# Starting the sums of bands 2 to 7 from a bank that ScalarE has written

## The edit

`mean_bank` is a new float32 tile in SBUF of 128 x 3 x 130: GpSimd fills it with 2^-98 at the start, and VectorE writes 2^-98 times the mean row of `Wh` into the first 128 columns of each of its three parts during band 0. While bands 1 to 6 run, `take_sums` gets one more ScalarE instruction behind its sixteen: it waits until the last of them is done and then copies `mean_bank` into the three banks just read. The bands that use these banks next, 2 to 7, begin with `start=False` and so add to what stands there, and leave out `add_mean`. Bands 0 and 1 are as before.

```diff
@@ -88,6 +88,7 @@
         ones = sb("ones", [P, P])
         tiny = sb("tiny", [P, P], BF16)
         mean_rows = sb("mean_rows", [P, BANK_TILES, FE], BF16)
+        mean_bank = sb("mean_bank", [P, BANK_TILES, FE])
         piece = sb("piece", [P, 3, F], BF16)
         rest = sb("rest", [P, 2, F])
         wext = sb("wext", [P, FE])
@@ -148,6 +149,7 @@
         xt_ready, ht_ready = sem("xt_ready"), sem("ht_ready")
         wh_done, d_ready, wh_ready = sem("wh_done"), sem("d_ready"), sem("wh_ready")
         hmean_ready, mwh_done, mean_rows_ready = sem("hmean_ready"), sem("mwh_done"), sem("mean_rows_ready")
+        mean_bank_ready, sums_read = sem("mean_bank_ready"), sem("sums_read")
 
         z_ready, z_turned, r_ready, rt_ready = sem("z_ready"), sem("z_turned"), sem("r_ready"), sem("rt_ready")
         first_gates, first_half = sem("first_gates"), sem("first_half")
@@ -297,6 +299,7 @@
             nc.gpsimd.memset(ones[:, :], 1.0).then_inc(consts, 1)
             nc.gpsimd.memset(tiny[:, :], TINY).then_inc(consts, 1)
             nc.gpsimd.memset(mean_rows[:, :, :], 0.0).then_inc(consts, 1)
+            nc.gpsimd.memset(mean_bank[:, :, :], TINY).then_inc(mean_bank_ready, 1)
 
             def normalise(n, odd):
                 row = [P, GROUP, F]
@@ -472,7 +475,14 @@
                     act.wait_ge(rt_ready, 1)
                     act.dma_start(r_rows, rt[0:NT, :]).then_inc(r_stored, 16)
 
-                def take_sums(band, half):
+                def start_sums(half):
+                    act.wait_ge(mean_bank_ready, 2)
+                    return nc.scalar.activation(
+                        acc[half].rearrange("p b t f -> p b (t f)"),
+                        mean_bank[:, :, :].rearrange("p t f -> p (t f)").unsqueeze(1).to_broadcast([P, 3, BANK_TILES * FE]),
+                        ACT.Copy)
+
+                def take_sums(band, half, start):
                     act.wait_ge(rden_ready, band + 1)
                     if not isinstance(band, int) or band >= 1:
                         act.wait_ge(out_ready, band)
@@ -481,6 +491,10 @@
                         by = rden[:, half, t // BANK_TILES, t % BANK_TILES:t % BANK_TILES + 1]
                         nc.scalar.activation(hbuf[:, rows], columns, ACT.Copy, scale=by)
                         ins = nc.scalar.activation(ebuf[:, rows], columns, ACT.Exp, scale=by)
+                    if start:
+                        ins.then_inc(sums_read, 1)
+                        act.wait_ge(sums_read, band + 1)
+                        ins = start_sums(half)
                     ins.then_inc(sums_taken, 1)
 
                 def first_words():
@@ -562,7 +576,7 @@
                         if u + RAW_SLOTS < UNITS or not last:
                             load_next(band, u)
                         if u == 6:
-                            take_sums(band - 1, 1 - half)
+                            take_sums(band - 1, 1 - half, not last)
 
                 first_band()
                 band_of_gates(1, 1)
@@ -718,6 +732,9 @@
 
                     dve.wait_ge(mwh_done, 1)
                     link(nc.vector.tensor_copy(mean_wh[:, :], ps[:, 7, 0:F]))
+                    dve.wait_ge(mean_bank_ready, 1)
+                    nc.vector.tensor_scalar(mean_bank[:, :, 0:F], mean_wh[:, :].unsqueeze(1).to_broadcast([P, BANK_TILES, F]),
+                                            TINY, None, ALU.mult).then_inc(mean_bank_ready, 1)
                     link(nc.vector.tensor_copy(piece[:, 0, :], mean_wh[:, :]))
                     link(nc.vector.tensor_tensor(rest[:, 0, :], mean_wh[:, :], piece[:, 0, :], ALU.subtract))
                     link(nc.vector.tensor_copy(piece[:, 1, :], rest[:, 0, :]))
@@ -1068,7 +1085,7 @@
 
                 def chunk_of_products(band, chunk, half, start=False, stop=False):
                     for u in range(STEPS):
-                        if stop and u == STEPS - 1:
+                        if stop and u == STEPS - 1 and isinstance(band, int) and band == 1:
                             add_mean(half)
                         multiply(band, chunk, u, half, start and u == 0, stop and u == STEPS - 1)
 
@@ -1132,9 +1149,10 @@
                             multiply(0, c, u, 0, False, last)
 
                 def band_of_products(band, half):
-                    if not isinstance(band, int) or band > 1:
+                    first = isinstance(band, int) and band == 1
+                    if not first:
                         pe.wait_ge(sums_taken, band - 1)
-                    chunk_of_products(band, 0, half, start=True)
+                    chunk_of_products(band, 0, half, start=first)
                     with pe.Fori(1, CHUNKS - 1) as chunk:
                         chunk_of_products(band, chunk, half)
                     chunk_of_products(band, CHUNKS - 1, half, stop=True)
```

## What the kernel has to compute

```python
def reference(x, adj, W, a):
    h = jnp.maximum(_layernorm(x, axis=-1), 0.0)
    Wh = h @ W                                      # 8192 x 128
    s1, s2 = Wh @ a[:128, 0], Wh @ a[128:, 0]
    e = leaky_relu(s1[:, None] + s2[None, :], negative_slope=0.2)
    attention = softmax(where(adj > 0, e, -9e15), axis=1)
    return x + elu(attention @ Wh)
```

## The kernel as it stood

| what | value |
|---|---|
| time, median of 3 runs | 978.71 us (978.19 to 981.23) |
| span of the profiled execution | 979.1 us |
| PE (TensorE matmul) busy | 952.1 us, 97%, 8448 instructions |
| DVE (VectorE) busy | 844.5 us, 86% |
| ACT (ScalarE) busy | 528.7 us, 54% |
| POOL (GpSimd) busy | 60.8 us, 6% |
| idle of PE before the products of line 1056, whole run | 1.1 us |
| idle of DVE before line 762, whole run | 107.2 us, of it 105.5 us ended by PE |
| chain of waits: share of PE, of line 1056 alone | 91%, 90% |
| TensorE clock granted | 9 tenths or more of full speed in 39 of 40 slices |

### Its profile

How to read it: one execution, slowest core, us unless ns; L and a number is a source line. 1 busy time by engine, 2 the same in 40 slices (tenths; PEclk the granted TensorE clock), 3 DMA queues, 4 the chain that set the end, 5 groups by cost and what they waited for, 6 DMA issues and landing times.

```text
span 979.1 us, 21343 instructions
## 1 busy us (share of the span) xinstructions
PE 952.1 (97%) x8448; PEld 947.5 (97%) x8448; DVE 844.5 (86%) x841; ACT 528.7 (54%) x358; POOL 60.8 (6%) x140
## 2 busy tenths in 40 slices
PE   4899999999999999999999999999999999999996
PEld 3899999999999999999999999999999999999995
DVE  4999889898888988898888988889888988889885
ACT  3778755655456545465446554564544654465520
POOL 3755200000000000000000000000000000000000
PEclk9999999999999999999999999999999999999998
DMA  9999999999999999999999999999999999999700
GB/s 250 315 344 339 327 248 288 335 275 355 331 301 266 307 336 305 278 280 337 325 289 284 273 352 297 301 267 310 330 313 276 267 335 326 290 287 283 224 1 24
DMA packets 276945, 280.73 MB, mean 287 GB/s; under 512 B 9696, under 2 KB 272032, under 8 KB 276896
## 3 DMA queue, kind: packets, MB, share of 16 engines
q1 hardware_dynamic: 140176, 143.48, 53.2%
q10 hardware_dynamic: 136720, 136.63, 50.1%
HBM read 275.84 MB, written 4.23 MB: 286 GB/s over the span
## 4 chain that ended last, share of the span: by engine, by line
PE 91%; DMA 3%; DVE 2%; POOL 1%; issue 1%; ACT 1%; SPq 1%; ACTq 0%; POOLq 0%
PE ps L1056 90%; DMA raw<-in_adj 3%; PE ps L1028 1%; PE ps L1065 0%; PE ps L1018 0%; DVE weights L756 0%; POOL big L305 0%; SPq L187 0%; POOL big L306 0%; DVE big L738 0%; DVE wh L695 0%; DVE big L881 0%; SPq L196 0%; POOL root L331 0%; ACT big L409 0%
## 5 line engine op out<-in xcount | busy, mean ns | idle before, releaser
L1056 PE MATMUL ps<-wh,weights 128*128 (+1 forms) x8064 | 905.0, 275 | 1.1 <-DVE weights L762 1.1
L1056 PEld LDWEIGHTS ps<-wh,weights 128*128 128x128 f32 x8064 | 903.1, 192 | 1.8 <-issue 1.2
L762 DVE SCALAR_TENSOR_TENSOR weights<-big,beta 128x1024 f32<-128x1024 f32 x504 | 636.2, 1274 | 107.2 <-PE ps L1056 105.5
L455 ACT ACTIVATE gate<-raw 128x4096 uint8<-128x4096 int32 x127 | 460.2, 3624 | 361.1 <-DVE big L738 317.0
L738 DVE STREAM_TRANSPOSE big<-gate 128x1024 int32<-128x1024 int32 x128 | 158.5, 1238 | 1.7 <-ACT gate L455 1.7
L482 ACT ACTIVATE big<-ps,rden 128x128 f32<-128x128 f32 x56 | 23.1, 412 | 15.2 <-issue 15.2
L483 ACT ACTIVATE big<-ps,rden 128x128 f32<-128x128 f32 x56 | 23.5, 419 | 0.0
L1079 PE MATMUL ps<-wh,weights 128*128 128x129 f32 x128 | 16.8, 287 | 2.9 <-ACT big L417 2.5
L578 ACT ACTIVATE big<-big 128x512 f32<-128x512 f32 x2 | 1.3, 630 | 33.7 <-DVE big L881 33.7
L1079 PEld LDWEIGHTS ps<-wh,weights 128*128 128x128 f32 x128 | 15.8, 201 | 3.5 <-issue 2.7
L1028 PE MATMUL ps<-wext,big 128*128 128x130 f32 x128 | 17.7, 295 | 0.4 <-issue 0.4
(11 more groups left out here) (98 smaller groups left out, 141.4 us busy)
## 6 DMA issues: line engine op xcount, KB each, us to landing
raw<-in_adj ACTq DMA_DIRECT2D x256, 512.0 KB, 11.1
raw<-in_adj SPq DMA_DIRECT2D x256, 512.0 KB, 11.4
out_x<-obuf SPq DMA_DIRECT2D x28, 128.0 KB, 10.6
big<-r_rows SPq DMA_DIRECT2D x6, 512.0 KB, 14.1
xs<-in_x ACTq DMA_DIRECT2D x16, 128.0 KB, 9.0
xs<-in_x SPq DMA_DIRECT2D x16, 128.0 KB, 10.5
out_x<-obuf SPq DMA_DIRECT2D x4, 64.0 KB, 1.7
out_x<-obuf ACTq DMA_DIRECT2D x4, 64.0 KB, 1.9
```

The source lines that it names most:

```text
L455: nc.scalar.activation(gate[:, u % GATE_SLOTS, :, :], raw[:, u % RAW_SLOTS, :, :], ACT.Sign)\
L762: nc.vector.scalar_tensor_tensor(weights[:, v % WT_SLOTS, :], rbc[:, half, :], beta[:, bass.ds(jt, 1)], turned_bytes[:, chunk, v // QUAD, ...
L1056: ins = nc.tensor.matmul(acc[half][:, t // BANK_TILES, t % BANK_TILES, 0:FD], weights[:, u % WT_SLOTS, t * P:(t + 1) * P], moving, start=s ...
```

## Measured

The edit hardly moved the run time (-0.33%).

| | before | after |
|---|---|---|
| median of 10 runs each | 980.45 us (978.15 to 981.32) | 976.11 us (975.26 to 978.65) |
| ratio | | 0.9967, interval 0.9958 to 0.9976 |
| span of the profiled execution | 979.1 us | 974.1 us |

By the measured ratio the kernel became 0.33% faster, with an interval of 0.24% to 0.42%. That is about 3.2 us. The two medians lie 4.3 us apart, which alone would make a ratio of 0.9956, and the spans 5.0 us, so the first thing to find is what in those differences is the change.

The account below looks back on a forecast made before the run. The prediction took TensorE to bound the kernel from band 1 on; 978.71 us less 2.94 us for the removed products, with nothing added for the copy, gave 975.8 us, range 974.8 to 977.1 us.

Parts of the forecast that it names:

- TensorE bounds the kernel and the products come straight off: TensorE from band 1 on: no gaps, so dropping three mean products in six bands saves 6 x 0.49 = 2.94 us.
- More likely within 0.3% than faster by more: Whole kernel: chances 0.51 for within 0.3%, 0.45 for faster by over 0.3%, 0.04 for slower by over 0.3%.
- Gate 7 had no room, so VectorE will wait 1.4 us: ScalarE behind the sums: the copy delays gate 7, ending at 425.31 us; VectorE's transpose at 425.09 us waits some 1.4 us.
- the second defence: VectorE's tiles ahead of TensorE: 3.0 us left at the worst tile, 1.6 us after the delay, so TensorE should not notice.
- the way to the other side that the prediction called strongest: ScalarE and loads delayed 4 us or more: TensorE starves about 1 us in each of six bands, 981.8 us; slower chance 0.04.
- GpSimd's fill and VectorE's row in band 0 fall where there is room: At the start and in band 0: about 0.4 us added on GpSimd and VectorE falls where there is room.

## Looking back

### Why the prediction was right in its sum and wrong in two of its steps

**TensorE bounds the kernel and the products come straight off: right.** The prediction took the 0.49 us of the three mean products in each of six bands off the end, 2.94 us. The stretch from the first mean product, at the end of band 0, to the last reciprocal went from 806.28 us to 803.32 us, 2.96 us. That the products are the cause, and all of it, is shown from both sides. With only the products left out, and nothing put in their place, the stretch was 803.33 us; with the products back beside the new copy it was 806.29 us. With four times the products in these bands it grew by 8.9 us, three times 2.96. TensorE has no idle time ahead of these products for them to hide in.

A product of 390 columns takes 0.165 us there, three in a row or twelve. The Trainium skill, "TensorE: Matmul & The Clock Gate", section "Back-to-back issue gap", has N / 2.4 + 2.5 ns for one isolated product at the higher clock, 165 ns for 390 columns as an estimate, and says that at large N this counts too much for a stream of products. The trace has the 165 ns in a stream as well.

**The time: inside the range, in part by luck.** The time forecast was 975.8 us and the median was 976.11 us. But the sum started from a median of three runs, 978.71 us, and the ten runs of the kernel before had a median of 980.45 us; from there the same 2.94 us would have given 977.5 us, above the upper end of the range, 977.1 us. The forecast put no term for this scatter of whole executions.

**"More likely within 0.3% than faster by more": the forecast that failed.** Its largest chance, 0.51, stood on a change of under 0.3%, though 2.94 us of 978.71 us is 0.3004%. The ratio came out at 0.9967, interval 0.9958 to 0.9976, which is faster, and 0.03% beyond that border. The one term of the sum, 2.94 us, measured 2.96 us, 0.302%, so its size moved nothing; the rest of the 0.33% is not a gain in the stretch, and the interval holds 0.302% easily. With only the products left out the stretch was as short, 803.33 us, and the ratio 0.9976, on the other side of the border. The step that failed is thus the last one, from a sum on the border to a side of it.

**Why the measured difference looks larger than 2.96 us: the start scatters, and no run shows the change having a part in it.** The profiled executions differ by 5.0 us, 1.93 us of it ahead of the end of band 0: the first mean product stands at 163.28 us before and 161.35 us after. In all profiled executions it stood as follows. The additions at the start are GpSimd's fill of `mean_bank` and VectorE's scaled row in it. The third column is the start of the first gate that VectorE forms; it waited for an adjacency load to land.

| kernel | additions at the start | first gate of VectorE, us | first mean product, us | from there to the last reciprocal, us |
|---|---|---|---|---|
| before | no | 21.11 | 163.28 | 806.28 |
| after | yes | 19.00 | 161.35 | 803.32 |
| products left out alone | no | 19.78 | 161.44 | 803.33 |
| copy and products | yes | 20.76 | 162.28 | 806.29 |
| additions at the start alone | yes | 20.23 | 162.31 | 806.29 |
| copy four times | yes | 21.33 | 162.85 | 803.33 |
| products four times | no | 21.23 | 162.91 | 815.17 |
| copy eight times | yes | 19.46 | 161.26 | 816.0 |

The first mean product moves over 2.0 us, with the additions and without them, and with the additions alone the kernel took 979.06 us, ratio 0.9998 (0.9989 to 1.0008). It goes with the landing: where the first gate began by 19.8 us the product stands at 161.3 to 161.4 us, at 20.2 to 20.8 us it stands at 162.3 us, and from 21.1 us on at 162.9 to 163.3 us. No run moved the landing by itself, so that it causes all of the scatter is not shown, nor what moves it. The last column repeats to 0.01 us for equal work on TensorE. The median of the kernel before, too, was 980.45, 979.23 and 978.89 us in three sets of runs (10, 29 and 3).

**"Gate 7 had no room, so VectorE will wait 1.4 us": wrong.** Gate 7 is the piece of adjacency that ScalarE forms right behind the sums, and so the first work that the copy delays. The prediction sized the delay of ScalarE well (1.4 us; gate 7 ended 1.22 us later) but paired the gate that ends at 425.31 us with the transpose that starts at 425.09 us. That transpose takes gate 6, formed by 415.75 us. Gate 7 is taken by the next one, at 430.45 us, so it had 5.1 us of room in this band, and 3.9 us after the change (ended 424.11, taken 428.03 us). VectorE did not wait for ScalarE at all: its idle time before the main tiles, 107.2 us before, is 105.8 us after, and what TensorE did not end of it is 1.7 us before and 1.8 us after. A transpose that starts before the gate has ended should have given the wrong pairing away.

Two things the prediction did not look at. Band 1 has far less room than band 3, which it read: 1.6 us for gate 7 before the change, 1.7 us after it, and 0.6 us in the kernel with copy and products. And the copy delays a second piece of work, VectorE's ELU of the sums, whose signal now comes behind the copy; there 4.4 us of room were left in band 3 and 2.2 us in band 1.

The miss cost nothing here, as the second defence, VectorE's lead of some 3 us over TensorE, was not called on by one copy. It decides how far the idea can be taken. If there had been no room, four copies in a row would have brought the kernel to about 988 us (an estimate from that lead); it took 976.13 us. With eight copies the room and then the lead ran out: in band 3 VectorE's ELU waited 3.79 us for the copies and its transpose 0.45 us for the gate, TensorE lost 12.7 us over six bands, and the kernel took 988.96 us. So the way to the other side that the prediction called strongest exists, but not from a delay of 4 us on, as it had it: counted from ScalarE's last reading of the sums, gate 7 came 4.8 us later than before with four copies and TensorE lost nothing; with eight it came 9.5 us later.

**GpSimd's fill and VectorE's row in band 0 fall where there is room: right**, as the ratio of 0.9998 with them alone shows.

The main cause of the outcome: 18 products of 0.165 us left the engine that bounds every band, 2.96 us, and the copy that replaces them (1.15 us, six times) ran in time that ScalarE had to spare, with 3.9 us left in bands 2 to 6 and 1.7 us in band 1 before VectorE took the next gate.

One thing no run here can show is whether the mean row reaches the sums. The Trainium skill, "PSUM — Partial Sum Buffer", section "The four PSUM rules", says that ScalarE's writes leave the status bits of PSUM alone, and that a product without the starting flag adds to what ScalarE wrote only where an earlier product left its bit set; elsewhere it overwrites. Here the products two bands earlier wrote these columns. (A status bit says whether TensorE has written a place since the last product with the flag.) But every row of this adjacency has itself as a neighbour, and 2^-98 of the mean vanishes beside its sum whether it was added or overwritten.

### What to carry to other kernels

When one engine runs without gaps, a small fixed job on it, even 0.165 us, costs its full length, and the same result written by an engine with half its time idle costs nothing as long as it ends before its readers come. Find each reader by the slot or the signal it waits for, not by the nearest start time in the timeline, and look at the tightest round of the loop and not at one that is typical (here band 1 had 1.6 us of room and band 3 had 5.1 us). Then count the room in two parts, what the delayed work has until its reader starts and what the reader is ahead of the engine that bounds. For a gain of 0.3% measure a stretch between two fixed instructions of the trace: here it repeated to 0.01 us, while whole executions scattered by 3 us.

### What the runs showed of the hardware that was not expected

Each stop of TensorE costs more than its idle time shows. In band 3 of the kernel with eight copies TensorE's idle times are 0.54 + 0.23 + 0.28 = 1.05 us, but from 412.79 us, where band 3's critical wait begins in the chain, to the same place of band 4 at 528.98 us it is 116.19 us, where 64 undisturbed steps take 114.36 us: 1.83 us are lost. The difference of 0.78 us is three times 0.26 us, and 0.26 us is what a row of TensorE is longer than its pitch (16 instructions stand as 2.05 us in the timeline and take 1.79 us in the chain). The rows end with the modelled end of the last product, so a stop costs its idle time and that overlap. All six bands bear this out:

```profile
PE ps L1076 <- DVE weights L782: 8.0, 18, 2.4
```

is TensorE's idle time in us, its stops and the longest of them, and 8.0 + 18 x 0.26 = 12.7 us, which is what the stretch lost.

ScalarE's write of 1170 elements to three banks of PSUM and TensorE's products into the three others ran side by side and TensorE lost nothing: 64 steps took 114.36 us with the copy among them and without it. The copy took 1.15 us in all six bands; no run has it without TensorE's products beside it.
